# The first instructions of TensorE in a fused attention and feed-forward kernel: other unread products, and the first keys ahead of the first turned rows

## The chip, the core and the metric

The kernel runs on one core of one Trainium2 chip. The metric is the device time of one execution in microseconds (us), as the median over several runs. The engines are named as in the profile: PE is TensorE, PEld its weight loads, DVE is VectorE, ACT is ScalarE, POOL is GpSimd, SP is SyncE.

## What is computed

The reference is a block of cross attention and a quantised feed-forward block over 32 batches of 128 tokens with 256 channels, and a context of 128 tokens with 192 channels for each batch:

```python
x = x + xattn(layernorm(x), ctx_768, Wq, bq, Wk, bk, Wv, bv, Wo, bo)
x = x + ffn(layernorm(x), clip_x, clip_down, w_gate, w_up, w_down)

def xattn(query, key_value, ...):     # 16 heads of 16 channels
    q, k, v = query @ Wq + bq, key_value @ Wk + bk, key_value @ Wv + bv
    attn = softmax(clip(q @ k.T * D ** -0.5, -CLAMP, CLAMP))
    return (attn @ v) @ Wo + bo

def ffn(x, ...):                      # fake quantisation to 8 bits
    xq = act_fake_quant(x, clip_x)    # one scale over the whole tensor
    h = act_fake_quant(silu(xq @ quant(w_gate).T) * (xq @ quant(w_up).T), clip_down)
    return h @ quant(w_down).T
```

## The kernel before

The attention works on one batch at a time, in single precision, and the feed-forward part on eight groups of four batches afterwards. Each engine has its own hand-written list of instructions, and the lists meet in semaphores. The attention is a software pipeline: `batch_steps` calls `step(b)` on every engine for b from -6 on, and within one step an engine does different stages of different batches.

On PE, step b does these stages, in this order: `turn_shifts(b)` turns the row maxima of batch b (line 517), `project_out(b - 3)`, `turn_rows(b)` turns the normalised rows xh of batch b + 2 (line 477), `shifted_scores(b)` (line 535), `scores(b + 1)` (line 506), `weigh(b)` (line 555), `project_keys(b)` for batch b + 2 (lines 439 and 441), `project_queries(b)` for batch b + 2 (line 455), and `project_values(b)` for batch b + 1 (lines 466 and 467). Stages of batches that do not exist are left out. So step -2 has only the turned rows, the keys and the queries of batch 0, and it is the first step in which PE has anything to do. Step -1 has a list of its own: scores(0), keys(1), rows(1), queries(1), values(0). Step 0 begins with one unread product.

A product of single precision is issued as two passes in the profile, so a matmul of the program is two rows there. For one batch the keys are four matmuls, two for each half of the channels: line 439 over 128 rows of the context, line 441 over the other 64 and the row of ones for the bias. The turned rows are two transposes, the queries four matmuls, and scores(0) eight matmuls of 256 columns in four row strips.

Ahead of the steps stand the unread products of `keep_busy` (line 407): matmuls into a bank that nobody reads, whose operands are constants that POOL has filled. POOL's fills begin with `ones` (128x128) and `vaug[0]` (128x512), each raising the semaphore pool_init by one. PE waits for two of them, does two products of 512 columns and one of 128, and then waits for the constants (consts_in) and DVE's first two fills.

These data meet in step -2:

- xh(0): the load of X(0) on SP's queue, DVE's statistics, POOL's rstd (line 988), DVE's normalisation (line 1162). `turn_rows` waits for it (xh_done).
- The context of batch 0: two loads on SP's queue (lines 354 and 356), and wk: two loads on ACT's queue (line 743). `project_keys` waits for both (ctx0_in, wk_in).
- wq: a load on ACT's queue. `project_queries` waits for it, and for ACT's copy of the turned rows to xhT (line 795).

ACT does for each batch: rows (line 795), keys (line 789), queries (line 771), in this order. The scores of batch 0 wait for both its keys and queries; DVE's row maxima (line 1061) follow the scores, then the shifts (line 1073), then PE's turned maxima (line 517), then DVE's qa (line 1086) and PE's shifted scores.

Of the kernel before, what the change touches and what calls it, by code (L numbers as in the profile page):

```python
# [22 lines left out]
P = 128  # L23
# [63 lines left out]
def wait(eng, sem, value):  # L87

    if not isinstance(value, int) or value > 0:
        eng.wait_ge(sem, value)  # L90
# [7 lines left out]
def xattn_ffn(nc, x, ctxT, Wq, Wk, Wv, Wo, vectors, w_gate, w_up, w_down, consts, out):  # L98
    with ExitStack() as stack:
        def sb(name, shape, dt=F32):  # L100
            return stack.enter_context(nc.sbuf_tensor(name, shape, dt))
# [16 lines left out]
        ones = sb("ones", [P, P])  # L118
# [30 lines left out]
        BANK_A, BANK_B, BANK_C, BANK_D = ps_g  # L149
# [21 lines left out]
        with ExitStack() as phase_a:  # L171
            def sba(name, shape, dt=F32):
                return phase_a.enter_context(nc.sbuf_tensor(name, shape, dt))
# [25 lines left out]
            vaug = [sba(f"vaug{k}", [P, H, 32]) for k in range(2)]  # L199
# [203 lines left out]
        def _(eng):  # L403
            def keep_busy(bank, stationary, moving, times):

                for _ in range(times):
                    eng.matmul(bank[:, :], stationary, moving, start=True, stop=True)  # L407

            eng.wait_ge(s["pool_init"], 2)
            keep_busy(BANK_A, ones[:, :], vaug[0][:, :, :].rearrange("p h d -> p (h d)"), 2)  # L410
            keep_busy(BANK_A[:, 0:P], ones[:, :], ones[:, :], 1)
            eng.wait_ge(s["consts_in"], 16)
            eng.wait_ge(s["dve_init"], 2)

            def tenant(b, name, bank):
                chain = TENANTS[bank]
                at, step = [t[0] for t in chain].index(name), b
                while True:
                    at -= 1
                    if at < 0:  # L420
                        at, step = len(chain) - 1, step - 1
                        if step.i is None and step.c < BEGIN:
                            return
                    _, offset, emptied, per, nth = chain[at]
                    before = step + offset
                    if step.i is not None or before.there():
                        wait(eng, s[emptied], before.count(per, nth))
                        return

            def project_keys(b):  # L430
                n = b + 2
                if not n.there():
                    return
                tenant(b, "K", "B")
                if n.i is None and n.c == 0:
                    eng.wait_ge(s["wk_in"], 32)
                eng.wait_ge(s[f"ctx{n.par}_in"], n.pair_count(32, 32))
                for c in range(KC):
                    eng.matmul(BANK_B[:, c * P:(c + 1) * P], wk[:, 0, c * P:(c + 1) * P],  # L439
                               ctx[n.par][:, 0, :], start=True, stop=False)  # L440
                    mm = eng.matmul(BANK_B[:, c * P:(c + 1) * P], wk[0:CK2 + 1, 1, c * P:(c + 1) * P],  # L441
                                    ctx[n.par][0:CK2 + 1, 1, :], start=False, stop=True)
                mm.then_inc(s["pe_k"], 1)

            def project_queries(b):
                n = b + 2
                if not n.there():
                    return
                tenant(b, "Q", "C")
                if n.i is None and n.c == 0:  # L450
                    eng.wait_ge(s["wq_in"], 16)
                wait(eng, s["act_xt"], n.count())
                for c in range(KC):
                    for k in range(KC):
                        mm = eng.matmul(BANK_C[:, c * P:(c + 1) * P], wq[:, k, c * P:(c + 1) * P],  # L455
                                        xhT[:, k, :], start=(k == 0), stop=(k == KC - 1))
                mm.then_inc(s["pe_q"], 1)

            def project_values(b):
                n = b + 1  # L460
                if not n.there():
                    return
                tenant(b, "V", "D")
                if n.i is None and n.c == 0:
                    eng.wait_ge(s["wv_in"], 32)
                eng.matmul(BANK_D[:, 0:C], ctx[n.par][:, 0, :], wv[:, 0, :], start=True, stop=False)  # L466
                eng.matmul(BANK_D[:, 0:C], ctx[n.par][0:CK2 + 1, 1, :], wv[0:CK2 + 1, 1, :],  # L467
                           start=False, stop=True).then_inc(s["pe_v"], 1)

            def turn_rows(b, bank=BANK_XT):  # L470
                n = b + 2
                if not n.there():
                    return

                wait(eng, s["xh_done"], n.count())
                for c in range(KC):
                    mm = eng.transpose(bank[:, c * P:(c + 1) * P], xh[n.par][:, c * P:(c + 1) * P], ident[:, :])
                mm.then_inc(s["pe_xt"], 1)

            def project_out(m, bank=BANK_WO):  # L480

                if not m.there():
                    return
                if m.i is None and m.c == 0:
                    eng.wait_ge(s["wo_in"], 128)
                wait(eng, s["dve_at"], m.count())
                for k in range(KC):
                    mm = eng.matmul(bank[:, 0:C], attnT[:, k, :], wo[:, k, :],  # L488
                                    start=(k == 0), stop=(k == KC - 1))
                mm.then_inc(s["pe_wo"], 1)  # L490

            def scores(b):
                if not b.there():
                    return
                wait(eng, s["act_km"], b.count(2, 2))
                wait(eng, s["act_q"], b.count())

                wait(eng, s["dve_qa"], (b - 1).count())
                if (b + 1).there() and (b.i is not None or b.c > 0):
                    wait(eng, s["act_xt"], (b + 1).count())  # L500
                if (b - 4).there():
                    wait(eng, s["dve_x1"], (b - 4).count())
                for c in range(KC):
                    for w in range(4):
                        rows = slice(32 * w, 32 * w + 32)
                        mm = eng.matmul(ps_s[:, w, 2 * c * P:2 * (c + 1) * P], qT[b.par][rows, c, :],  # L506
                                        km[b.par][rows, c, :, :].rearrange("p e t -> p (e t)"),
                                        start=True, stop=True)
                mm.then_inc(s["pe_s"], 1)

            def turn_shifts(b):
                if not b.there():
                    return
                wait(eng, s["dve_m"], b.count())
                for e in range(2):
                    at = (P + 16) * e
                    mm = eng.transpose(BANK_M[:, e * P:(e + 1) * P], shifts[:, at:at + P], ident[:, :])  # L517
                mm.then_inc(s["pe_m"], 1)
# [20 lines left out]
            def weigh(b):  # L539
                m = b - 1  # L540
                if not m.there():
                    return
                tenant(b, "PV", "A")
                wait(eng, s["act_v"], m.count())
                wait(eng, s["pool_clip"], m.count())
                wait(eng, s["dve_clip"], m.count())
                weigh_tiles(m, range(4), BANK_A[:, :]).then_inc(s["pe_pv"], 1)
# [31 lines left out]
            def step(b):  # L579
                if b.i is None and b.c == 0:  # L580
                    keep_busy(BANK_A, ones[:, :], wq[:, :, :].rearrange("p k c -> p (k c)"), 1)
                if b.i is None and b.c == -1:


                    scores(b + 1)
                    project_keys(b)
                    turn_rows(b, BANK_A)
                    project_queries(b)
                    project_values(b)
                    return  # L590
                turn_shifts(b)
                project_out(b - 3)
                turn_rows(b)
                shifted_scores(b)
                scores(b + 1)
                weigh(b)
                project_keys(b)
                project_queries(b)
                project_values(b)

            def last_batches():
# [30 lines left out]
                mm.then_inc(s["pe_wo"], 1)  # L632

            batch_steps(step)
            last_batches()

# [889 lines left out]
```

## Time and profile before

| | |
|---|---|
| median of 3 runs | 351.83 us (351.59 to 352.89) |
| the profiled execution | 351.5 us |
| its span, first to last instruction | 349.7 us |
| granted clock of TensorE, mean of the records | 0.989 |
| busy: PE, DVE, ACT, POOL | 93%, 90%, 79%, 72% |
| chain that ended last, by engine | PE 57%, DVE 23%, issue 10%, ACT 7% |

The profile comes from one execution, and all its times count from the start of the span. A row of the timeline gives the start, the length, the engine, the line, the operation with its output and inputs, the number of instructions merged into the row, and in brackets the idle time of the engine just before with what ended it. "Issue" is an idle time for which the profile shows no reason. PE's mean busy share is no measure of its pace: a matmul's length changes with the clock that the chip grants.

### The profile page before, as it was taken

Reading aid. Unit: us, or ns where it says so; the run is one execution under the profiler, and the core shown is the slowest. Engines: PE = TensorE matmul, PEld = TensorE weight load, DVE = VectorE, ACT = ScalarE, POOL = GpSimd, SP = SyncE. Lnnn points to the kernel's source line nnn. Section 1 sums busy time; section 2 is a strip of 40 time slices with the busy share of each in tenths; the row PEclk is TensorE's granted clock in tenths of the full one; section 3 lists DMA queues with packets and bytes.
Section 4 is the critical chain, followed back from the end, with each engine's and each line's share of the span. In section 5 each row is a group of like instructions: output and inputs, shape, how many; then the busy total and the mean of one; then the engine's idle time right before and its main releaser. Section 6 shows DMA issues by size and latency. Waiting matters only on the chain.

```text
span 349.7 us, 10841 instructions
## 1 busy us (share of the span) xinstructions
PE 326.1 (93%) x3999; PEld 244.1 (70%) x3999; DVE 314.8 (90%) x623; ACT 276.2 (79%) x522; POOL 250.3 (72%) x423
## 2 busy tenths in 40 slices
PE   8789999999999899999999999999969999987995
PEld 5667887877888678888888888886734444443553
DVE  3689999999999999999899999999985999988897
ACT  3388878798888898888888888887828999839980
POOL 4855688998889799898989899966535777541341
PEclk9999999999999999999999999999989999998999
DMA  6545101110101101001111000000000000000535
GB/s 181 153 130 146 31 26 42 41 31 26 30 29 38 43 29 31 29 28 38 47 28 29 28 24 15 14 13 2 2 0 2 1 3 0 0 3 0 176 126 180
DMA packets 19760, 15.71 MB, mean 45 GB/s; under 512 B 2426, under 2 KB 19452, under 8 KB 19708
## 3 DMA queue, kind: packets, MB, share of 16 engines
q1 hardware_dynamic: 18704, 14.16, 13.5%
q10 hardware_dynamic: 1004, 0.86, 0.8%
q8 instruction: 32, 0.52, 0.6%
q14 instruction: 20, 0.16, 0.2%
HBM read 10.82 MB, written 4.19 MB: 43 GB/s over the span
## 4 chain that ended last, share of the span: by engine, by line
PE 57%; DVE 23%; issue 10%; ACT 7%; DMA 1%; DVEq 0%; POOL 0%; ACTq 0%; POOLq 0%
PE ps_g L535 6%; PE ps_s L506 6%; PE ps_g L555 6%; PE ps_g L455 6%; DVE mx L1061 5%; PE ps_s L488 4%; PE ps_g L439 4%; PE ps_g L441 3%; PE ps_g L466 3%; PE ps_g L467 3%; PE ps_g L407 3%; PE ps_g L670 2%; PE ps_g L731 2%; DVE qa L1086 2%; ACT Hb L885 2%
## 5 line engine op out<-in xcount | busy, mean ns | idle before, releaser
L754 ACT ACTIVATE pT<-ps_g 128x512 f32<-128x512 f32 x126 | 65.1, 604 | 22.8 <-PE ps_g L535 22.7
L1061 DVE TENSOR_REDUCE mx<-ps_s 128x16 f32<-128x2048 f32 x32 | 73.3, 2289 | 4.1 <-PE ps_s L506 3.5
L760 ACT ACTIVATE pT<-pT 128x1024 f32<-128x1024 f32 x63 | 67.4, 1070 | 0.0
L952 POOL TENSOR_SCALAR pT<-pT 128x1024 f32<-128x1024 f32 x31 | 32.3, 1041 | 18.0 <-ACT pT L760 16.6
L535 PE MATMUL ps_g<-qa,ka 32*128 32x128 f32 x1024 | 37.6, 282 | 3.1 <-issue 2.3
L535 PEld LDWEIGHTS ps_g<-qa,ka 32*128 32x128 f32 x1024 | 32.2, 186 | 9.0 <-issue 8.9
L506 PE MATMUL ps_s<-km,qT 32*128 32x256 f32 x512 | 34.6, 379 | 3.3 <-ACT xhT L795 2.5
L455 PE MATMUL ps_g<-xhT,wq 128*128 128x128 f32 x256 | 33.9, 275 | 0.6 <-ACT xhT L795 0.6
L555 PE MATMUL ps_g<-pT,vaug 128*32 128x128 f32 x992 | 33.5, 276 | 0.0
L944 POOL TENSOR_TENSOR ka<-km,spare_row 128x512 f32<-128x512 f32 x32 | 33.5, 1046 | 0.0
L488 PE MATMUL ps_s<-wo,attnT 128*128 128x256 f32 x124 | 32.0, 381 | 0.8 <-DVE attnT L1158 0.8
L1043 POOL TENSOR_TENSOR Hb<-Hb,upc 128x512 f32<-128x512 f32 x20 | 25.3, 1272 | 10.1 <-ACT upc L892 10.1
L555 PEld LDWEIGHTS ps_g<-pT,vaug 128*32 128x32 f32 x992 | 25.2, 109 | 10.1 <-ACT pT L754 9.9
L455 PEld LDWEIGHTS ps_g<-xhT,wq 128*128 128x128 f32 x256 | 31.1, 191 | 0.8 <-issue 0.8
L982 POOL TENSOR_TENSOR attn<-o,rc 128x256 f32<-128x256 f32 x31 | 19.6, 632 | 16.4 <-DVE rc L1151 16.4
L789 ACT ACTIVATE km<-ps_g,evenodd 128x256 f32<-128x256 f32 x64 | 26.9, 472 | 4.1 <-PE ps_g L441 4.1
L1086 DVE SCALAR_TENSOR_TENSOR qa<-qT,own_rows,ps_s 128x256 f32<-128x256 f32 x64 | 26.0, 447 | 4.3 <-PE ps_s L517 4.2
L439 PE MATMUL ps_g<-ctx,wk 128*128 128x128 f32 x128 | 28.4, 304 | 0.3 <-ACT pT L754 0.3
L992 POOL TENSOR_TENSOR rstd<-vareps,minus_half 128x1 f32<-128x1 f32 x30 | 28.0, 932 | 0.0
L506 PEld LDWEIGHTS ps_s<-km,qT 32*128 32x128 f32 x512 | 24.6, 186 | 4.4 <-issue 3.3
L885 ACT ACTIVATE Hb<-ps_g,gate_scale 128x512 f32<-128x512 f32 x40 | 27.0, 703 | 0.9 <-PE ps_g L670 0.7
L1367 DVE TENSOR_REDUCE HMAX<-Hb 128x1 f32<-128x512 f32 (+2 forms) x24 | 26.2, 1123 | 0.7
(179 smaller groups left out, 808.1 us busy)
## 6 DMA issues: line engine op xcount, KB each, us to landing
X<-in_x SPq DMA_DIRECT2D x32, 128.0 KB, 2.3
out<-y SPq DMA_DIRECT2D x15, 256.0 KB, 2.4
ctx<-in_ctxT SPq DMA_DIRECT2D x32, 64.0 KB, 1.8
ctx<-in_ctxT SPq DMA_DIRECT2D x32, 32.0 KB, 2.0
wd_f<-in_w_down SPq DMA_DIRECT2D x1, 704.0 KB, 4.3
wg_f<-in_w_gate SPq DMA_DIRECT2D x1, 640.0 KB, 4.3
wu_f<-in_w_up SPq DMA_DIRECT2D x1, 640.0 KB, 4.5
wq<-in_Wq ACTq DMA_DIRECT2D x1, 256.0 KB, 4.3
```

Of the source, the lines that this page charges most:

```text
L439: eng.matmul(BANK_B[:, c * P:(c + 1) * P], wk[:, 0, c * P:(c + 1) * P], ctx[n.par][:, 0, :], start=True, stop=False)
L455: mm = eng.matmul(BANK_C[:, c * P:(c + 1) * P], wq[:, k, c * P:(c + 1) * P], xhT[:, k, :], start=(k == 0), stop=(k == KC - 1))
L488: mm = eng.matmul(bank[:, 0:C], attnT[:, k, :], wo[:, k, :], start=(k == 0), stop=(k == KC - 1))
L506: mm = eng.matmul(ps_s[:, w, 2 * c * P:2 * (c + 1) * P], qT[b.par][rows, c, :], km[b.par][rows, c, :, :].rearrange("p e t -> p (e t)"), st ...
L535: mm = eng.matmul(bank[:, j * P:(j + 1) * P], ka[b.par][rows, c, e, :], qa[rows, c, e, :], start=True, stop=True)
L555: mm = eng.matmul(strips[32 * j:32 * j + 32, w // 2, w % 2], vaug[m.par][:, head(w, j), :], pT[m.par][:, w, j * P:(j + 1) * P].rearrange(" ...
L754: eng.activation(pT[b.par][:, w, :], STRIPS[w], ACT.Relu, scale=-1.0).then_inc(s["act_neg"], 1)
L760: eng.activation(tiles, tiles, ACT.Exp, scale=-1.0).then_inc(s["act_exp"], 1)
L885: eng.activation(hidden(g, m), ps_gate[i % 2][:, :], ACT.Silu, scale=gate_scale[:, m:m + 1]) \
L944: eng.tensor_tensor(ka[n.par][:, :, :, :], km[n.par][:, :, :, :], row, ALU.add).then_inc(s["pool_ka"], 1)
L1061: eng.tensor_reduce(mx[:, :, :], ps_s[:, :, :].rearrange("p w (j t) -> p w j t", j=4), AX.X, ALU.max).then_inc(s["dve_max"], 1)
L1086: rows = eng.scalar_tensor_tensor(out=qa[:, :, e, :], in0=qT[b.par][:, :, :], scalar=own_rows[:, e:e + 1], in1=shift, op0=ALU.mult, op1=AL ...
```

## The change

Three things change, all on PE. The wait ahead of the unread products is for POOL's first fill alone (`ones`). The products are seven of 128 columns with `ones` on both sides, in place of two of 512 columns and one of 128. And step -2 calls the keys first, then the turned rows, then the queries.

```diff
-            eng.wait_ge(s["pool_init"], 2)
-            keep_busy(BANK_A, ones[:, :], vaug[0][:, :, :].rearrange("p h d -> p (h d)"), 2)
-            keep_busy(BANK_A[:, 0:P], ones[:, :], ones[:, :], 1)
+            eng.wait_ge(s["pool_init"], 1)
+            keep_busy(BANK_A[:, 0:P], ones[:, :], ones[:, :], 7)
             eng.wait_ge(s["consts_in"], 16)
             eng.wait_ge(s["dve_init"], 2)
...
             def step(b):
                 if b.i is None and b.c == 0:
                     keep_busy(BANK_A, ones[:, :], wq[:, :, :].rearrange("p k c -> p (k c)"), 1)
+                if b.c == -2:
+
+                    project_keys(b)
+                    turn_rows(b)
+                    project_queries(b)
+                    return
                 if b.i is None and b.c == -1:
```

The first matmuls of PE before the change, with the semaphores that they wait for. ps_g is a bank of the accumulators and ps_s the banks of the scores, and the names behind the arrow are the two operands; lines 439 and 441 are the keys, 477 the turned rows, 455 the queries, 506 the scores of batch 0:

```order
L407 MATMUL ps_g<-vaug,ones 128x512 [waits pool_init]
L407 MATMUL ps_g<-vaug,ones 128x512
L407 MATMUL ps_g<-ones 128x128
L477 MATMUL ps_s<-consts_sb,xh 128x128 [waits xh_done,dve_init,consts_in]
L477 MATMUL ps_s<-consts_sb,xh 128x128
L439 MATMUL ps_g<-ctx,wk 128x128 [waits ctx0_in,wk_in]
L441 MATMUL ps_g<-ctx,wk 128x128
L439 MATMUL ps_g<-ctx,wk 128x128
L441 MATMUL ps_g<-ctx,wk 128x128
L455 MATMUL ps_g<-xhT,wq 128x128 [waits act_xt,wq_in]
```

The same place in the changed kernel, where every line number of these stages is one lower:

```order
L407 MATMUL ps_g<-ones 128x128 [waits pool_init]
L407 MATMUL ps_g<-ones 128x128 x6
L438 MATMUL ps_g<-ctx,wk 128x128 [waits wk_in,ctx0_in,dve_init,consts_in]
L440 MATMUL ps_g<-ctx,wk 128x128
L438 MATMUL ps_g<-ctx,wk 128x128
L440 MATMUL ps_g<-ctx,wk 128x128
L476 MATMUL ps_s<-consts_sb,xh 128x128 [waits xh_done]
L476 MATMUL ps_s<-consts_sb,xh 128x128
L454 MATMUL ps_g<-xhT,wq 128x128 [waits act_xt,wq_in]
L454 MATMUL ps_g<-xhT,wq 128x128 x3
```

The wait for the context and for wk now stands directly behind the unread products, and the turned rows stand directly ahead of the queries. The lists of SP, ACT, POOL and DVE have the same instructions in the same order as before, the loads among them.

## Rows read from the trace of the kernel before

**Rows 1.** The chain of waits in order of time: start us, length us, what.
```profile
0.71 0.20 POOL ones L937
0.92 0.46 POOL vaug L937
1.44 4.21 PE ps_g L407 x6
5.65 0.53 PE ps_s L477 x2
...
7.68 0.91 PE ps_g L455 x8
...
9.38 1.15 PE ps_s L506 x16
```

**Rows 2.** Timeline of the launch, 4.9 to 9.4 us, all engines' rows that matter.
```profile
4.96 0.41 DVE L1162 TENSOR_SCALAR xh<-X,mv,rstd 128x256 f32<-128x256 f32 x1 [0.54 <-POOL rstd L988]
5.52 0.66 PE L477 MATMUL ps_s<-consts_sb,xh 128*128 128x128 f32 x2
5.97 0.63 PE L439 MATMUL ps_g<-ctx,wk 128*128 128x128 f32 x2
6.22 0.37 ACT L795 COPY xhT<-ps_s 128x256 f32<-128x256 f32 x1 [1.45 <-PE ps_s L477]
6.40 0.64 PE L441 MATMUL ps_g<-ctx,wk 65*128 65x128 f32 x2
7.52 1.06 PE L455 MATMUL ps_g<-xhT,wq 128*128 128x128 f32 x8
9.38 1.15 PE L506 MATMUL ps_s<-km,qT 32*128 32x256 f32 x16 [0.81 <-ACT qT L771]
```

**Rows 3.** Issue of the context's second load for batch 0, and its landing.
```profile
1.63 0.55 SPq L356 DMA_DIRECT2D ctx<-in_ctxT  x1
DMA to landing us min/median/max: 3.8/3.8/3.8
```

**Rows 4.** Timeline of PE and ACT from 10.4 to 12.4 us.
```profile
10.79 0.39 PE L441 MATMUL ps_g<-ctx,wk 65*128 65x128 f32 x2
11.01 0.39 PE L439 MATMUL ps_g<-ctx,wk 128*128 128x128 f32 x2
11.46 0.38 PE L477 MATMUL ps_g<-consts_sb,xh 128*128 128x128 f32 x2
11.88 0.37 ACT L795 COPY xhT<-ps_g 128x256 f32<-128x256 f32 x1 [2.64 <-PE ps_g L477]
12.39 1.13 PE L455 MATMUL ps_g<-xhT,wq 128*128 128x128 f32 x8 [0.55 <-ACT xhT L795]
```

**Rows 5.** Line 439's PE passes, from 5 to 7.2 us and from 10.4 to 12 us.
```profile
L439 PE MATMUL ps_g<-ctx,wk x4: 421/421/421, 6.0 to 7.0; 128*128 128x128 f32 x4
L439 PE MATMUL ps_g<-ctx,wk x4: 273/275/377, 10.5 to 11.1; 128*128 128x128 f32 x4
```

**Rows 6.** Stretches: busy us of each engine, then PEclk, DMA share, GB/s.
```profile
256.90:259.70 2.80, 0.01 (x1) 0.04 (x1) 2.46 (x7) 0.00 (x0) 0.77 (x2) 1.00 0.00 0
260.20:263.50 3.30, 3.30 (x15) 1.55 (x12) 1.66 (x6) 0.97 (x2) 0.00 (x0) 0.52 0.00 0
263.60:267.00 3.40, 2.81 (x19) 1.40 (x20) 1.65 (x5) 3.28 (x6) 1.07 (x2) 1.00 0.02 5
```

**Rows 7.** Timeline, DVE and PE after the scores of batch 0.
```profile
10.69 2.29 DVE L1061 TENSOR_REDUCE mx<-ps_s 128x16 f32<-128x2048 f32 x1 [1.02 <-PE ps_s L506]
13.01 0.35 DVE L1073 TENSOR_SCALAR shifts<-mx 128x16 f32<-128x16 f32 x1
13.36 0.60 PE L466 MATMUL ps_g<-wv,ctx 128*128 128x256 f32 x2
13.79 0.60 PE L467 MATMUL ps_g<-wv,ctx 65*128 65x256 f32 x2
14.23 1.02 PE L407 MATMUL ps_g<-wq,ones 128*128 128x512 f32 x2
15.09 0.38 PE L517 MATMUL ps_s<-consts_sb,shifts 128*128 128x128 f32 x2
15.51 0.87 DVE L1086 SCALAR_TENSOR_TENSOR qa<-qT,own_rows,ps_s 128x256 f32<-128x256 f32 x2 [2.14 <-PE ps_s L517]
```

## Prediction

> **What bounds the kernel at this place.** I read the chain of waits first. At the launch it runs along PE without a gap [rows 1]: the unread products from 1.44 to about 5.65 us, the turned rows, the keys, the queries, and after ACT's part the scores of batch 0 at 9.38. So PE's list sets when the attention starts. But which of its entries really held it back? The timeline says [rows 2]: xh(0) is finished at 4.96 + 0.41 = 5.37 us, and the turned rows start at 5.52, 0.15 later. The unread products ended just then, so they held up next to nothing; the first read product starts when its input is there. The keys follow at 5.97, each pair of passes 0.43 behind the last (5.97 to 6.40), and while they run, ACT copies the turned rows (6.22 to 6.59). The queries start at 7.52, right behind the keys. That copy is hidden behind the keys now.
>
> The second thing to see is when the keys' own data come. The second load of the context is issued at 1.63 and lands 3.8 us later, at 5.43 [rows 3]. That is no earlier than xh(0). Both inputs of step -2 come at the same time, within 0.1 us.
>
> The third is PE's clock. The same pass of 128 columns takes 421 ns at 6 us and 275 ns at 10.5 us [rows 5], and pairs of passes start 0.43 us apart against 0.22 [rows 2, 4]. These are the clock's two levels, 1.2 and 2.4 GHz. The rise lies near 7.5 us: the queries' eight passes fit in 1.06 us. Ahead of it PE had been at work since 1.44 without a pause in the chain [rows 1], some 6.1 us. The other launch of PE in this trace, before the feed-forward part, says the same: after a stretch with almost no PE work (0.01 us busy in 2.8) the granted clock is 0.52 from 260.2 to 263.5, with PE busy in all of it, and 1.00 behind it [rows 6]. PE began there at about 259.7, so that rise came after 3.9 us of work without a pause.
>
> **The change, part by part.**
>
> The earlier wait. POOL's `ones` ends at 0.91, `vaug` at 1.38 [rows 1]. PE started 0.06 after the latter, so it starts near 0.97: 0.47 us earlier. Nothing that is read comes earlier by it.
>
> The seven products. Each is two passes, 0.43 us for a pair at the lower clock [rows 2], so 7 x 0.43 = 3.0 us. With some 0.15 us to get going they end near 4.1 us. The keys cannot start before their data at 5.43 plus the 0.15 that the turned rows needed: 5.58. So PE, which was never idle here, is idle for some 1.4 us. The products themselves cost nothing; that hole may cost a lot, below.
>
> The order. At the lower clock the keys take 4 x 0.43 = 1.72, so the turned rows start at 7.30 instead of 5.52. From there to ACT's copy it took 6.22 - 5.52 = 0.70, the copy takes 0.37, and the queries start 0.14 behind a copy (12.39 against 11.88 + 0.37) [rows 4]. That gives 8.51 against 7.52: **+0.99 us**. Nothing covers the copy any more. What is gained, the keys 0.4 us earlier, is worth nothing: ACT has them done in time, and the scores waited for the queries [rows 2]. DVE, POOL, SP and the loads do the same things at the same times; the wait for the context has nothing queued behind it on PE that could have run but the turned rows, which is the cost just counted.
>
> The clock. Up to here I let the queries run as before. But with holes of 1.4 us (data) and some 0.5 us (the copy), PE has no unbroken run before the scores of batch 0. If the rise waits for one, the queries stay slow: 4 x 0.43 and a last pass that is 421 rather than 275 ns, 1.72 + 0.15 = 1.87 to 1.91 against 1.06, **+0.85**. The scores, 1.15 us at the higher clock [rows 2], take twice that: **+1.15**. Now the unbroken run begins with the scores, at 9.38 + 0.99 + 0.85 = 11.22, and by the two runs seen (3.9 and 6.1 us) the clock rises between 15.1 and 17.3. The scores end at 13.5. Next come the keys of batch 1, 0.88 us at the higher clock (four pairs 0.22 apart, rows 4) and twice that at the lower, **+0.88**; they end near 15.1. With the transposes' start this comes to 0.99 + 0.85 + 1.15 + 0.88 + 0.1 = **+4.0 us**. If the rise comes at the later bound, the queries of batch 1 (another 0.88) are slow as well, about +5. The upper end is the lower clock until the turned maxima of batch 0: keys 0.88, turned rows 0.22, queries 0.88, values 0.86 and the unread product of step 0 0.86, together 3.7 us in the place of 0.98 counted above, so 2.99 + 3.7 = +6.7. The lower end is a clock that rises where it did: +1.0. I take +4.0, by the run before the feed-forward part, since it is the one whose beginning and end the profile shows best [rows 6].
>
> On this the Trainium skill, in TensorE: Matmul & The Clock Gate, Part 1, says that a throttled clock is the resting state, that activity releases it, and that the moment of release is not tied to the start of the kernel. By that rule the same two kernels could differ by a microsecond from run to run, and an earlier start of PE could as well bring the rise before the hole. That is the third rival below.
>
> Is the delay carried on to the end? Behind the scores DVE waits 1.02 us for them, and again 2.14 us for the turned maxima, while PE runs through keys, queries, values and an unread product up to 15.09 [rows 7]. The shifts were ready at 13.36, so in this piece it is PE that decides, and every later stage stands behind qa on DVE or behind PE's list. I count it one to one.
>
> **Sum.** The profiled execution took 351.5 us (span 349.7 and 1.8 around it); with +4.0 that is 355.5. The median of the runs stands 0.33 higher, so I predict 355.8 against 351.83. About 0.5%, 1.8 us, is what a measurement of this kernel can tell from no change.
>
> **The rivals.**
>
> *Only the order costs.* The hole of 1.4 us does not keep the clock down, and it rises near 7.5 us as before. For it: the one stretch of PE with many short waits in the trace, 7.6 to 12.4 us, shows no fall back to the slow lengths [rows 4, 5]. Against it: the two rises that the trace shows both stand at the end of work without a pause. Time: +1.0, 352.8 us. It is decided by the length of the queries' eight passes, 1.06 or about 1.9.
>
> *The clock rises early, and nothing is slower.* PE starts 0.47 us earlier, and seven products from 0.97 to 4.1 are enough for the rise before the keys. Then the keys take 0.88 from 5.58, to 6.46; the turned rows reach ACT in 11.88 - 11.46 = 0.42 [rows 4], 6.88; with 0.37 and 0.14 the queries start at 7.39 against 7.52: -0.1 us, 351.7. For it: the earlier start. Against it: before the change PE ran from 1.44 to 7.0 at least with the slow lengths [rows 5], nearly twice as long as the new products last. It is decided by the length of the first key passes, 275 or 421 ns, and if the clock rose and fell again in the hole, it is the forecast and not this.
>
> *The keys' data are early.* The landing at 5.43 is late against the load's neighbours only by other transfers. If it came by 4.1, there would be no hole: the keys would end at 4.15 + 1.72 = 5.9, and the queries would start at 5.9 + 0.70 + 0.37 + 0.14 = 7.1, 0.4 earlier. Against it: the loads and their order are the same. Time: 351.4 us. It is decided by the start of the first keys, below or above 5.4.
>
> **How the numbers follow.** The forecast, the clock stays low over the hole: 0.55, with its own range 354.7 to 358.5 (2.9 to 6.7 us more). Only the order costs: 0.25. An early rise: 0.10. Early data: 0.07. Something that is much slower for another reason: 0.03. The range 351.6 to 358.4 takes in the first three cases. Slower by over 0.5%: the forecast and the last, 0.58. Faster by over 0.5% would need the third and fourth case together and some luck with the slow stretches near the end, 0.04. Within 0.5%: 0.38.
>
> **What would show it.** Right: unread products from about 0.97 to 4.1; PE idle for 1.4 us until 5.6 and released by the context's load; keys ahead of turned rows, passes of 421 ns; ACT's copy near 8.0 with PE idle beside it; queries at 8.5 with slow passes; scores of batch 0 near 11.2, over 2 us long; fast passes again only between 15 and 17 us; turned maxima of batch 0 near 19 instead of 15.09. Wrong: key passes of 275 ns, keys before 5.4, or turned maxima under 16.5 us.

## The result and the profile after

| | before | changed |
|---|---|---|
| median | 351.44 us (16 runs, 349.78 to 357.86) | 357.31 us (16 runs, 352.99 to 357.81) |
| profiled execution, span | 351.5, 349.7 us | 357.58, 355.8 us |

The ratio is 1.0159, with a 95% interval of 1.0137 to 1.0180: the changed kernel is slower. The difference of the medians is 5.9 us, where the prediction had 4.0. The 16 runs are not spread evenly: 12 lie between 356.8 and 357.8, the other four between 353.0 and 355.3. The kernel before can be as slow, only rarely: one of its 16 runs here took 357.86, and none of the 61 in the groups of the experiments did, one in 77 in all. The ratios leave out executions that are over 1.5% above the fastest of their kernel; since some variants below have two groups of times, their medians and counts are given beside the ratio.

The chain of waits of the changed kernel, in order of time (start us, length us, what):

```profile
1.64 3.89 DMA wk<-in_Wk
5.52 0.25 issue
5.77 0.77 PE ps_g L438 x2
6.54 0.43 PE ps_g L440 x2
6.97 0.43 PE ps_g L438 x2
7.39 0.43 PE ps_g L440 x2
7.82 0.44 PE ps_s L476 x2
...
8.28 0.38 ACT xhT L800
8.66 0.14 issue
8.80 2.06 PE ps_g L454 x8
```

In the place of 4.2 us of unread products [rows 1] the chain has a load: the attention now starts when wk is there. The keys, the turned rows, ACT's copy and the queries stand one behind the other, and the pair of passes takes 0.43 us, the lower clock.

The timeline of PE in the same execution:

```profile
0.97 3.35 PE L407 MATMUL ps_g<-ones 128*128 128x128 f32 x14 [0.97 <-POOL ones L942]
5.77 0.77 PE L438 MATMUL ps_g<-ctx,wk 128*128 128x128 f32 x2 [1.45 <-DMA wk<-in_Wk]
...
8.80 2.05 PE L454 MATMUL ps_g<-xhT,wq 128*128 128x128 f32 x8 [0.55 <-ACT xhT L800]
...
11.65 2.09 PE L505 MATMUL ps_s<-km,qT 32*128 32x256 f32 x16 [0.81 <-ACT qT L776]
13.67 0.80 PE L438 MATMUL ps_g<-ctx,wk 128*128 128x128 f32 x2
...
16.73 2.05 PE L454 MATMUL ps_g<-xhT,wq 128*128 128x128 f32 x8 [0.55 <-ACT xhT L800]
18.57 1.06 PE L465 MATMUL ps_g<-wv,ctx 128*128 128x256 f32 x2
19.42 0.90 PE L466 MATMUL ps_g<-wv,ctx 65*128 65x256 f32 x2
20.16 1.02 PE L407 MATMUL ps_g<-wq,ones 128*128 128x512 f32 x2
21.02 0.38 PE L516 MATMUL ps_s<-consts_sb,shifts 128*128 128x128 f32 x2
```

The reader sees three things. PE is idle for 1.45 us ahead of the keys. The queries take 2.05 us where they took 1.06, and the scores 2.09 where they took 1.15 [rows 2]. And the slow lengths go on: the queries of batch 1 take 2.05 against 1.13 [rows 4], the first pair of values 1.06 against 0.60 [rows 7]. The unread product at 20.16 is the first row as long as in the kernel before (1.02), so the clock rose near 20 us. Before the change it rose near 7.5.

Stage by stage, the start in both profiles and what each piece adds:

| stage | before | changed | later by |
|---|---|---|---|
| queries of batch 0 | 7.52 | 8.80 | 1.28 |
| scores of batch 0 | 9.38 | 11.65 | 2.27 |
| queries of batch 1 | 12.39 | 16.73 | 4.34 |
| turned maxima of batch 0 | 15.09 | 21.02 | 5.93 |
| end of the span | 349.7 | 355.8 | 6.1 |

Everything is lost by 21 us. From the turned maxima to the end the two take the same: 349.7 - 15.09 = 334.6 and 355.8 - 21.02 = 334.8 us.

### The profile page after: what moved, and what is told of

The parts are those of the page before. It is cut to its first block, busy times and chain, and to the rows that moved or that the text cites. A ratio compares the mean times of both kernels' runs of the same rounds, so it can differ in the third digit from the quotient of the medians.

```text
span 355.8 us, 10850 instructions
## 1 busy us (share of the span) xinstructions
PE 330.1 (93%) x4000; PEld 249.3 (70%) x4007; DVE 314.8 (88%) x623; ACT 276.2 (78%) x522; POOL 250.8 (71%) x423
## 4 chain that ended last, share of the span: by engine, by line
PE 55%; DVE 23%; issue 11%; ACT 7%; DMA 2%; POOL 1%; DVEq 0%; ACTq 0%
PE ps_s L505 6%; PE ps_g L454 6%; PE ps_g L534 6%; PE ps_g L554 6%; DVE mx L1066 4%; PE ps_g L438 4%; PE ps_s L487 4%; PE ps_g L440 3%; PE ps_g L465 3%; PE ps_g L466 3%; PE ps_g L736 2%; DVE HMAX L1372 2%; DVE qa L1091 2%; PE ps_g L675 2%; ACT pT L765 1%
## 5 line engine op out<-in xcount | busy, mean ns | idle before, releaser
L505 PE MATMUL ps_s<-km,qT 32*128 32x256 f32 x512 | 35.6, 388 | 3.3 <-ACT xhT L800 2.5
L454 PE MATMUL ps_g<-xhT,wq 128*128 128x128 f32 x256 | 35.8, 285 | 1.1 <-ACT xhT L800 1.1
L454 PEld LDWEIGHTS ps_g<-xhT,wq 128*128 128x128 f32 x256 | 32.7, 200 | 1.9 <-issue 1.9
L987 POOL TENSOR_TENSOR attn<-o,rc 128x256 f32<-128x256 f32 x31 | 19.6, 633 | 16.2 <-DVE rc L1156 16.2
```

## The experiments

All twelve profiles are read with the same two numbers: the start of the turned maxima of batch 0, and the rest of the span behind it. The medians of the kernel before that belong to a group of experiments are 350.92 (31 runs) for the first four, 349.95 (7 runs) for the next four and 350.87 (23 runs) for the last two. The middle group is small, five runs between 349.7 and 350.6 and two at 352.0, so that a difference from its median comes out some 1 us larger than one from the others would.

| kernel | median us (runs) | range | turned maxima, rest of span |
|---|---|---|---|
| order alone | 351.36 (10) | 350.7 to 352.1, and three at 358.0 | 21.43, 334.7 |
| small products alone | 353.62 (10) | 350.2 to 358.5 | 16.22, 333.9 |
| change with eleven products | 351.36 (10) | 350.9 to 353.2 | 15.24, 334.4 |
| old order, ten small products | 351.52 (10) | 349.6 to 351.9 | 14.19, 335.7 |
| old order, shorter old tiles | 353.81 (4) | 349.9 to 356.7 | 15.98, 335.7 |
| change, copy's pause filled | 353.76 (4) | 352.2 to 354.6 | 17.13, 335.7 |
| change, both pauses filled | 353.15 (4) | 352.0 to 355.1 | 17.34, 334.4 |
| change with nine products | 352.56 (4) | 351.6 to 355.6 | 15.50, 334.6 |
| old order, ten, scores' pause filled | 351.10 (12) | 349.8 to 352.3 | 14.25, 333.8 |
| the same, and twelve more later | 350.27 (12) | 349.8 to 351.7 | 14.47, 333.8 |

**The order alone.** The changed kernel with the old products.

```diff
-            eng.wait_ge(s["pool_init"], 1)
-            keep_busy(BANK_A[:, 0:P], ones[:, :], ones[:, :], 7)
+            eng.wait_ge(s["pool_init"], 2)
+            keep_busy(BANK_A, ones[:, :], vaug[0][:, :, :].rearrange("p h d -> p (h d)"), 2)
+            keep_busy(BANK_A[:, 0:P], ones[:, :], ones[:, :], 1)
```

> The old unread products (two of 512 columns, one of 128, ending near 5.5 us), with the keys ahead of the turned rows. Theory (the hole that the short products leave keeps the clock low): there is almost no hole here, so the clock rises between 7.5 and 9 us and the order costs its 1.0 us, at most 1.9: 352.4 to 353.4 us against 351.4. Rival (the order is to blame for the low clock, since the copy's wait is now a gap of its own): the whole loss of the change, 356 to 357.5.

Measured: neither theory alone. Seven of ten executions took 350.7 to 352.1 us, 0.2% above the kernel before (ratio 1.0020, 1.0000 to 1.0039, without the three), and three took 358.0, as much as the worst of the change. The profile is of one of the three; its timeline of PE:

```profile
5.99 0.76 PE L439 MATMUL ps_g<-ctx,wk 128*128 128x128 f32 x2 [0.34 <-DMA wk<-in_Wk]
...
9.01 2.05 PE L455 MATMUL ps_g<-xhT,wq 128*128 128x128 f32 x8 [0.55 <-ACT xhT L801]
11.86 2.09 PE L506 MATMUL ps_s<-km,qT 32*128 32x256 f32 x16 [0.81 <-ACT qT L777]
...
20.48 1.11 PE L407 MATMUL ps_g<-wq,ones 128*128 128x512 f32 x2
```

PE's pause ahead of the keys is only 0.34 us here, yet the clock stayed low until about 20.5 us; it did not rise in the unread products either, which ran from 1.44 to 5.6 without a pause. So the late rise does not need the pause of 1.4 us; with the new order it comes in 3 of 10 without it, where the old order with the same products had it in 1 of 77. The order brings two pauses with it, 0.34 us for wk and 0.55 behind the turned rows, and this run does not tell them apart.

**The products alone.** The seven small products with the old order.

```diff
-            eng.wait_ge(s["pool_init"], 2)
-            keep_busy(BANK_A, ones[:, :], vaug[0][:, :, :].rearrange("p h d -> p (h d)"), 2)
-            keep_busy(BANK_A[:, 0:P], ones[:, :], ones[:, :], 1)
+            eng.wait_ge(s["pool_init"], 1)
+            keep_busy(BANK_A[:, 0:P], ones[:, :], ones[:, :], 7)
```

> The seven small products from the fill of ones on, with the old order (turned rows, then keys). Theory: PE is idle from 4.1 to 5.5 us, the clock stays low over queries and scores of batch 0, first fast pass behind 14 us, 4 to 5 us slower: 355.4 to 356.5. Rival (the order is to blame): no slower than before, 351 to 352, fast queries at 7.5 us.

Measured: 353.62, 2.7 us above the kernel before: a loss, as the theory had it, but smaller than its 4 to 5 us (ratio 1.0061, 1.0034 to 1.0089, without one execution of 358.54, which is as slow as the change). The timeline of PE in its profile shows why:

```profile
0.97 3.36 PE L407 MATMUL ps_g<-ones 128*128 128x128 f32 x14 [0.97 <-POOL ones L936]
5.30 0.66 PE L476 MATMUL ps_s<-consts_sb,xh 128*128 128x128 f32 x2 [0.97 <-DVE xh L1161]
...
7.80 1.91 PE L454 MATMUL ps_g<-xhT,wq 128*128 128x128 f32 x8
10.52 1.15 PE L505 MATMUL ps_s<-km,qT 32*128 32x256 f32 x16 [0.81 <-ACT qT L770]
```

There is the pause of 0.97 us, and the queries are slow (1.91), but the scores at 10.52 are fast again. In the old order PE runs from the turned rows at 5.30 through keys and queries to 9.7 without a pause, and the clock rises at the end of that.

**The change without the pause.** Eleven small products instead of seven.

```diff
-            keep_busy(BANK_A[:, 0:P], ones[:, :], ones[:, :], 7)
+            keep_busy(BANK_A[:, 0:P], ones[:, :], ones[:, :], 11)
```

> The change with eleven small products in the place of seven, which end near 5.8 us, when the keys' data are there. Theory: with the hole gone only the order is left to pay, 1.0 to 1.9 us, 352.4 to 353.4, and the clock rises between 5 and 9 us. Rival (the small tile gives too little work to raise the clock, or the order keeps it down): as slow as the change, 356 to 357.5.

Measured: 351.36, ratio 1.0016 (0.9998 to 1.0035), and none of ten over 353.2. The theory holds. The loss, 0.4 us in the medians, looks smaller than the 1.0 to 1.9 that it said; the table behind the last experiment shows that it is 1.2 where executions with the same clock near the end are compared. One number in the diff takes back 5.9 - 0.4 = 5.5 us of the change. The clock rose before the first read product, as the timeline of PE shows:

```profile
0.97 4.50 PE L407 MATMUL ps_g<-ones 128*128 128x128 f32 x22 [0.97 <-POOL ones L942]
5.70 0.46 PE L438 MATMUL ps_g<-ctx,wk 128*128 128x128 f32 x2 [0.22 <-DMA wk<-in_Wk]
...
7.60 1.13 PE L454 MATMUL ps_g<-xhT,wq 128*128 128x128 f32 x8 [0.55 <-ACT xhT L800]
```

**The old order with small products and no pause.** Ten of them.

```diff
-            eng.wait_ge(s["pool_init"], 2)
-            keep_busy(BANK_A, ones[:, :], vaug[0][:, :, :].rearrange("p h d -> p (h d)"), 2)
-            keep_busy(BANK_A[:, 0:P], ones[:, :], ones[:, :], 1)
+            eng.wait_ge(s["pool_init"], 1)
+            keep_busy(BANK_A[:, 0:P], ones[:, :], ones[:, :], 10)
```

> The old order with ten small products from the fill of ones on, ending near 5.4 us with xh(0). Theory: no hole and no price of the order, so as before or up to 0.5 us faster, 350.9 to 351.5, by a PE that is at work 0.47 us earlier. Rival (small tile too little work): 3 us or more slower.

Measured: 351.52, ratio 1.0004 (0.9982 to 1.0026). The tile is innocent: ten small products raise the clock as well as the old ones. Its profile is at the turned maxima 0.9 us ahead of the kernel before (14.19), and still ends no earlier, which the last two experiments take up. Against the run with eleven products in the new order, the launch of this profile is 1.05 us ahead, both with a fast clock from the first keys on:

```profile
14.19 0.38 PE L516 MATMUL ps_s<-consts_sb,shifts 128*128 128x128 f32 x2
15.24 0.38 PE L516 MATMUL ps_s<-consts_sb,shifts 128*128 128x128 f32 x2
```

That is the price of the order, and of wk's landing, when the clock plays no part. The medians do not show it (351.52 and 351.36), since near the end the two kernels met the lower clock in different shares of their executions; that too stands behind the last experiment.

**Old tiles, same pause.** One product of 512 columns and two of 128.

```diff
-            keep_busy(BANK_A, ones[:, :], vaug[0][:, :, :].rearrange("p h d -> p (h d)"), 2)
-            keep_busy(BANK_A[:, 0:P], ones[:, :], ones[:, :], 1)
+            keep_busy(BANK_A, ones[:, :], vaug[0][:, :, :].rearrange("p h d -> p (h d)"), 1)
+            keep_busy(BANK_A[:, 0:P], ones[:, :], ones[:, :], 2)
```

> The old order and the old tile of 512 columns, but less of it: one product of 512 columns and two of 128, from the second fill on, so that they end near 4.1 us as the change's do. Theory (the hole does it, not the tile): the clock rises late as with the small products alone, near 10 us or later, and the time is 1.5 to 5 us above that of the kernel before. Rival (the small tile raises the clock less well): as the kernel before, 350.5 to 351.5, with a rise between 5 and 8 us.

Measured: 353.81, four runs between 349.9 and 356.7, ratio 1.0056 (0.9990 to 1.0121) by three of them, without the one of 356.7. The profile has PE idle for 1.18 us ahead of the turned rows, queries of 1.70 us and fast scores at 10.28, much as with the small products alone (1.91 and 10.52):

```profile
5.54 0.66 PE L477 MATMUL ps_s<-consts_sb,xh 128*128 128x128 f32 x2 [1.18 <-DVE xh L1162]
7.77 1.70 PE L455 MATMUL ps_g<-xhT,wq 128*128 128x128 f32 x8
10.28 1.15 PE L506 MATMUL ps_s<-km,qT 32*128 32x256 f32 x16 [0.81 <-ACT qT L771]
```

With four runs the interval does not exclude no change; the profile speaks for the pause and against the tile.

**The change with the copy's pause filled.**

```diff
                     project_keys(b)
                     turn_rows(b)
+                    keep_busy(BANK_A[:, 0:P], ones[:, :], ones[:, :], 2)
                     project_queries(b)
                     return
```

> The change, with two more unread products of 128 columns between the turned rows and the queries, where PE waits 0.55 us for ACT's copy. They take 0.85 us at the lower clock, so the queries start up to 0.3 us later. Theory (every pause in front of the rise puts it off): PE now runs from the keys at 5.8 to the queries' end near 11 us without a pause, the clock rises between 9 and 12 us, and the time falls from 357.3 to 353 to 354.5. Rival (only the pause of 1.4 us ahead of the keys counts): no better than the change, 357 or more.

Measured: 353.76, ratio 1.0085 (1.0044 to 1.0127), as the theory had it. The pause ahead of the keys is 1.61 us, longer than in the change, and in the timeline of PE the clock rises all the same:

```profile
5.94 0.77 PE L438 MATMUL ps_g<-ctx,wk 128*128 128x128 f32 x2 [1.61 <-DMA wk<-in_Wk]
...
8.21 1.06 PE L407 MATMUL ps_g<-ones 128*128 128x128 f32 x4
9.06 1.56 PE L454 MATMUL ps_g<-xhT,wq 128*128 128x128 f32 x8
11.43 1.15 PE L505 MATMUL ps_s<-km,qT 32*128 32x256 f32 x16 [0.81 <-ACT qT L777]
```

Two more unread products, which push the queries back, cut the loss from 5.9 to 3.8 us in the medians, and from 1.6% to 0.85% by the ratios, each against the kernel before of its own group; none of the four runs is over 354.6, where 12 of 16 of the change were over 356.8. In the profile the turned maxima come at 17.13 in the place of 21.02. So it is the second pause, 0.55 us behind the turned rows, that makes a late rise out of one that would come near 10 us.

**Both pauses filled.** As before, and two more ahead of the scores.

```diff
+                    keep_busy(BANK_A[:, 0:P], ones[:, :], ones[:, :], 2)
                     scores(b + 1)
                     project_keys(b)
```

> As the run before, and two more unread products ahead of the scores of batch 0, where PE waits 0.8 us for ACT's queries. Theory: an unbroken run from 5.8 us on whatever the clock does, so the rise comes at 12 us at the latest, in every execution: 352.5 to 354, with little spread. Rival (only the first pause counts): 357 or more, as the change.

Measured: 353.15, ratio 1.0079 (1.0033 to 1.0126). The median is as the theory had it; "little spread" is not: 352.0 to 355.1 in four runs. The third pause matters little, since the rise had come before it.

**Nine products.**

```diff
-            keep_busy(BANK_A[:, 0:P], ones[:, :], ones[:, :], 7)
+            keep_busy(BANK_A[:, 0:P], ones[:, :], ones[:, :], 9)
```

> The change with nine small products in the place of seven: they end near 5.0 us, so the pause ahead of the keys is some 0.8 us in the place of 1.4. Theory (a shorter pause makes a late rise rarer): a median between that with eleven products (351.4) and that of the change (357.3), with executions near both. Rival (any pause does it): 357 in nearly all executions.

Measured: 352.56, ratio 1.0072 (1.0017 to 1.0126), between the kernels with eleven and with seven (three runs of 351.6 to 353.3 and one of 355.6). Its timeline of PE holds a surprise:

```profile
0.97 3.80 PE L407 MATMUL ps_g<-ones 128*128 128x128 f32 x18 [0.97 <-POOL ones L942]
5.96 0.46 PE L438 MATMUL ps_g<-ctx,wk 128*128 128x128 f32 x2 [1.20 <-DMA wk<-in_Wk]
```

The 18 passes end at 4.77. The seven products of the change ended at 4.32, and two more at 0.43 each would end at 5.2, so the last ones were fast. The rise came during the unread products, and the pause of 1.20 us behind it did not undo it: the first keys are fast. In this profile a pause of this length cost nothing behind the rise but its own time.

**The scores' pause filled, in the old order.** On top of the old order with ten products.

```diff
+                    keep_busy(BANK_A[:, 0:P], ones[:, :], ones[:, :], 2)
                     scores(b + 1)
                     project_keys(b)
```

> The old order with ten small products (as in the run of that kind), and two more unread products ahead of the scores of batch 0, in PE's wait of 0.8 us. Theory (what matters is an early rise, and a pause behind it does no harm): as with the ten products alone, turned maxima of batch 0 near 14.2 us in the profile, 350.5 to 351.6 us, within 0.2% of the kernel before. Rival (the pauses behind the rise still cost something): 1 us faster than the ten products alone.

Measured: 351.10, ratio 0.9999 (0.9981 to 1.0017). As the theory had it, and the turned maxima come at 14.25 against 14.19: a pause behind the rise costs nothing here, and filling it gives nothing.

**And a pause near the end.** Twelve more products between the attention and the feed-forward part.

```diff
-            keep_busy_between(BANK_A, wg_q, 8)
+            keep_busy_between(BANK_A, wg_q, 20)
```

> As the run before, and twelve more unread products of 512 columns behind the attention, in PE's wait of 2.8 us for DVE ahead of the feed-forward part (20 in the place of 8). Theory (the pauses of PE near the end bring a stretch of 3.4 or 6.8 us at the lower clock, which gives back what the launch gains): no lower clock around 260 us, and from the turned maxima of batch 0 to the end 334.0 to 334.5 us where the run with ten products had 335.7; 0.3 to 1.3 us faster than the run before. Rival (that stretch lies beside other work): no difference between the two.

Measured: 350.27, ratio 0.9982 (0.9966 to 0.9998): a little faster than the kernel before, and 0.8 us below the median of the run before it, though the two were not compared with an interval of their own. Three profiles show what is at stake there. The view by stretches gives for 258.5 to 265.2 us the busy us of PE, PEld, DVE, ACT and POOL, then the granted clock, DMA share and GB/s. With ten products in the old order and nothing else:

```profile
258.50:265.20 6.70, 5.71 (x21) 2.82 (x22) 2.58 (x10) 2.77 (x4) 0.80 (x1) 0.51 0.01 2
```

The same stretch with the scores' pause filled as well:

```profile
258.50:265.20 6.70, 5.01 (x34) 2.60 (x35) 3.31 (x12) 4.21 (x7) 1.04 (x1) 1.00 0.01 2
```

And with the twelve more products:

```profile
258.50:265.20 6.70, 5.11 (x34) 2.43 (x34) 3.46 (x12) 3.93 (x6) 1.04 (x1) 1.00 0.01 2
```

The first had the lower clock (0.51) in all of it, did 21 passes where the others did 34, and needed 335.7 us for the rest of its span where they needed 333.8. The twelve profiles fall in three groups by the time that they spend at the lower clock between 256 and 272 us. Where there is none (small products alone, and the last two), the rest of the span is 333.8 or 333.9 us. Where it is some 3.4 us (the kernel before, the change, the order alone, eleven and nine products, both pauses filled), it is 334.4 to 334.8. Where it is over 6 us (ten products, the shorter old tiles, the copy's pause filled), it is 335.7. That explains how a profile 0.9 us ahead at the launch ended with the others.

The pause of PE in front of it is as long in the kernel before, which met the lower clock, as in the run with the scores' pause filled, which did not; the twelve products fill it. The rows of the three timelines, in the order before, scores' pause filled, twelve more:

```profile
259.69 0.55 PE L328 MATMUL ps_s<-spread_diag,ones 128*128 128x128 f32 x2 [2.82 <-DVE spread_diag L1326]
258.82 0.46 PE L328 MATMUL ps_s<-spread_diag,ones 128*128 128x128 f32 x2 [2.81 <-DVE spread_diag L1326]
259.11 0.46 PE L328 MATMUL ps_s<-spread_diag,ones 128*128 128x128 f32 x2 [0.22 <-DVE spread_diag L1326]
```

Whether the products do anything is told by all executions together, as the mean granted clock of each is on record. It leaves out what lies ahead of the first rise (the changed kernel's profile has 0.989 like that of the kernel before, though its first 20 us ran at the lower clock), so it tells how much of the lower clock an execution met later on:

| kernel | mean clock 0.993 and more: executions, median us | 0.990 and less: executions, median us |
|---|---|---|
| before (group of 31) | 14, 350.08 | 17, 351.52 |
| before (group of 23) | 9, 350.25 | 14, 351.50 |
| order alone, without the three of 358.0 | 5, 351.18 | 2, 351.69 |
| change with eleven products | 8, 351.28 | 2, 352.56 |
| old order, ten small products | 4, 349.96 | 6, 351.74 |
| the same, scores' pause filled | 5, 349.91 | 7, 351.25 |
| the same, and twelve more later | 12, 350.27 | none |

The twelve products took away the executions with the lower clock, 7 of 12 in the run before it and 14 of 23 in the kernel before, and such an execution takes some 1.3 us more. That the products keep the clock up there is shown by these counts. The net gain is small, 0.8 us between the two medians, which were not compared with an interval of their own; against the executions of the run before that kept the higher clock anyway (349.91), the products seem to cost some 0.4 us. The table also gives the price of the order in the medians: 351.18 and 351.28 against 350.08, 1.1 to 1.2 us. The ten small products, alone or with the scores' pause filled, show only 0.1 to 0.3 us less than the kernel before, so that the 0.9 us by which that one profile led at the launch is not what executions gain in general. Eleven products had the higher clock in 8 of 10, which hid the price in the median of all; whether the new order makes the lower clock near the end rarer or this was chance, no run settles.

## Why the prediction was right, and where it missed

The direction and the mechanism were right: the unread products end too early, PE pauses ahead of the keys, the clock stays at the lower level over the read products, and the whole delay is carried to the end one to one (5.93 us at the turned maxima, 6.1 at the end). The measured time lies within the range of the forecast for the reason that its upper end was given, the lower clock until the turned maxima; the +4.0 itself missed. By its steps:

- *The earlier wait*: PE starts at 0.97, as said, and nothing read comes earlier.
- *The seven products* were said to end near 4.1; the row ends at 0.97 + 3.35 = 4.3. The pause is 1.45 us, predicted 1.4. But it is wk that releases the keys (landing 3.89 us after its issue at 1.64), not the context's load (landed at 5.43 before the change) as the prediction said. Keys at 5.77, predicted 5.58.
- *The order*: +1.28 us at the queries, predicted +0.99. 0.19 is the later wk, and 0.13 the first pair of keys, whose second half follows after 0.56 us instead of 0.43: its weights are loaded only from 5.74 on, and its first pass takes 552 ns where 421 is the rule.
- *The slow queries and scores*: the step from queries to scores adds 2.27 - 1.28 = 0.99 (predicted 0.85); the scores last 2.09 against 1.15, so 0.94 more (predicted 1.15).
- *The moment of the rise* is the step that failed. "Now the unbroken run begins with the scores [...] and by the two runs seen (3.9 and 6.1 us) the clock rises between 15.1 and 17.3." PE did run without a pause from 11.65 to about 16.2, 4.5 us, and the clock did not rise; after the copy's pause of 0.55 it ran again from 16.73, and the rise came near 20. The prediction let the keys of batch 1 be slow (0.88); the turned rows, queries and values were slow as well, and from the start of the scores to the turned maxima 5.93 - 2.27 = 3.7 us were lost in place of 1.15 + 0.88 + 0.1 = 2.1. That is 1.5 of the 1.9 us between 4.0 and 5.9; the order (0.3) and the queries (0.1) are the rest.
- *The rivals*: "only the order costs" fell for the change, but it is what eleven products show, and its +1.0 is near the 1.05 us of the profiles and the 1.1 to 1.2 of the medians at like clocks. An early rise of the clock fell for seven products; with nine, ten and eleven it is in the profiles. Early data fell: wk landed at 5.5.

The 3.9 us from which the prediction took its moment of the rise were also a weak witness. In the row of the kernel before for the start of that run, PE worked on at the higher clock for a part of the 0.4 us:

```profile
259.70:260.10 0.40, 0.40 (x3) 0.35 (x4) 0.00 (x0) 0.00 (x0) 0.00 (x0) 0.79 0.00 0
```

So it was no run that began at the lower clock, as the one at the scores did. (By the prediction's own terms the keys of batch 1 would end at 13.5 + 1.76 = 15.3, not 15.1, which changes nothing.)

On the rule of the Trainium skill (TensorE: Matmul & The Clock Gate, Part 1) that the moment of release is not tied to the start of the kernel, the runs agree: one and the same kernel, the order alone, takes 351 us in seven executions and 358 in three, with a profile of the latter that has its clock rise near 20.5 us. The spread is several microseconds, where the prediction drew only one from that rule.

The experiments also correct the weight of the causes. The prediction took the pause of 1.4 us as the cause and the copy's pause as an addition. Each alone costs less than the two together: the pause with the old order 2.7 us, the order without it some 1.1 us in seven of ten executions and 7 in three, both 5.9. The new order breaks the stretch from the first read product to the end of the queries in two; with the copy's pause filled, the loss falls to 353.76 - 349.95 = 3.8 us (3.0 by the ratio) even with the first pause in place. Why a run of 4.5 us at the lower clock ended without a rise, while others of under 4 us brought one, no run here settles beyond this: the moment differs from execution to execution, and the more the first stretch is broken, the more often the late rise comes (1 of 77 executions unbroken, 3 of 10 with the order alone, 12 of 16 with the change, told by their times; a profile of the late rise exists for the last two).

## What to carry to other kernels

Unread products that warm TensorE have to last until the first read product can start, and that is set by the slowest load, not by the first data to arrive: measure in the trace when the last of the awaited semaphores lands, and add a product rather than save one (going from seven to eleven was worth 5.5 us here). Order the first read stages so that no engine's copy stands between them while the clock is still low; keys beside the copy hide it, keys ahead of the turned rows leave it bare, which put the launch back by a microsecond even at the full clock. And time such launches over many executions, since the same program has two groups of times that one profile cannot show; where the mean granted clock of each execution is known, compare executions of like clock, which here brought out a price of 1.1 to 1.2 us that the medians of all had as 0.4.

## What the runs showed of the hardware

- A pause of 1.20 us behind the rise left the clock up (nine products), while 0.97 us ahead of it put the rise off by some 2 us or more (products alone, fast only at the scores).
- The clock's rise came after unbroken work of very different length: some 6 us in the kernel before, between 3 and 4.6 us from PE's start in the kernels with nine to eleven products, and not within the 4.5 us from 11.65 us on in the changed kernel, nor within the 4.2 us from 1.44 on with the order alone.
- Near the end of the kernel, a stretch at the lower clock appears (some 3.4 us), doubles (6.7 us) or is missing, from one profile to the next, though the instructions from the launch on are the same in all but the last; PE's pause of 2.8 us in front of it was followed by the lower clock in the kernel before and not with the scores' pause filled. The rest of the span behind the launch varies with it from 333.8 to 335.7 us, more than the launch itself can gain.
